# Graphs 4 and 5 of a two-layer graph attention kernel: the last output steps on VectorE in place of ScalarE and GpSimd

## The edit

The output of unit 2 (graphs 4 and 5) takes the form that units 3 and 4 have. On VectorE Ynb2 becomes Yc2 and Ye2, each of two operations of 128x256; Yn2 leaves ScalarE, and Yg2 and Yo2 leave GpSimd. The store of unit 2 waits for VectorE.

```diff
-ALONE = 3
+ALONE = 2
 ACT_ORDER
-    ... oTe3 oTe4 Mae3 Mbe3 Mbe4 Mae4 Yn2
+    ... oTe3 oTe4 Mae3 Mbe3 Mbe4 Mae4
 DVE_ORDER
-    ... On3 On4 Ynb1 Ov3 Ov4 Yb2 Yst2 ob3 Ynb2
-    Yb3 Yst3 Yb4 Yst4 Yc3 Ye3 Yc4 Ye4
+    ... On3 On4 Ynb1 Ov3 Ov4 Yb2 Yst2 ob3 Yc2
+    Ye2 Yb3 Yst3 Yb4 Yst4 Yc3 Ye3 Yc4 Ye4
 POOL_ORDER
-    ... ob2 Yp0 Yg0 Yo0 Yp1 ob4 Yg1 Yp2 Yo1 Yg2 Yp3
-    Yp4 Yo2
+    ... ob2 Yp0 Yg0 Yo0 Yp1 ob4 Yg1 Yp2 Yo1 Yp3 Yp4
```

More of the change, by code:

```diff
@@ L48 @@
     Gh13 Gh14 Gh15 P2e0 Oe0 Ru1 Nh4 Re1 Wn12 Ru2 We12 Re2 Wh12 Wn13 Wn14 We13 We14 P2e2 On1 We15 Wh14 Mae0 Oe1 Wh15
-    Oe2 oTe1 oTe2 Yn0 Nh6 Ru3 Nh7 Re3 Mbe1 Mae1 Ru4 Re4 P2e3 P2e4 Mbe2 Oe3 Oe4 Yn1 oTe3 oTe4 Mae3 Mbe3 Mbe4 Mae4 Yn2
+    Oe2 oTe1 oTe2 Yn0 Nh6 Ru3 Nh7 Re3 Mbe1 Mae1 Ru4 Re4 P2e3 P2e4 Mbe2 Oe3 Oe4 Yn1 oTe3 oTe4 Mae3 Mbe3 Mbe4 Mae4
 """.split()
@@ L56 @@
     Gl14 Gl15 Nd3 Nh3 On0 Nd4 Ov0 Rm1 Nd5 Rr1 Rp1 oTe0 Nh5 P2e1 Rm2 Wv12 Rr2 Rp2 Wv13 Wh13 Mbe0 Wn15 Wv14 Wv15 On2
-    Ov1 ob1 Ov2 Yb0 Yst0 Ynb0 Nd6 Nd7 Rm3 Rr3 Rp3 Rm4 Mae2 Rr4 Rp4 Yb1 Yst1 On3 On4 Ynb1 Ov3 Ov4 Yb2 Yst2 ob3 Ynb2
-    Yb3 Yst3 Yb4 Yst4 Yc3 Ye3 Yc4 Ye4
+    Ov1 ob1 Ov2 Yb0 Yst0 Ynb0 Nd6 Nd7 Rm3 Rr3 Rp3 Rm4 Mae2 Rr4 Rp4 Yb1 Yst1 On3 On4 Ynb1 Ov3 Ov4 Yb2 Yst2 ob3 Yc2
+    Ye2 Yb3 Yst3 Yb4 Yst4 Yc3 Ye3 Yc4 Ye4
 """.split()
@@ L61 @@
     LNp0 whL2 LNp1 whL0 whL1 LNp2 woL0 woL1 woL2 woL3 LNp3 LNp4 Sp0 xb3 Sp1 Hl3 xb2 xb0 Sp2 Hl4 Sp3 xb1 Wl0 Wl1 xb4
-    Sp4 Wl2 Wl3 Sp5 Sp6 Sp7 Wl4 Wl5 Wl6 Wl7 Wl11 ob0 Wl12 Wl13 Wl14 Wl15 ob2 Yp0 Yg0 Yo0 Yp1 ob4 Yg1 Yp2 Yo1 Yg2 Yp3
-    Yp4 Yo2
+    Sp4 Wl2 Wl3 Sp5 Sp6 Sp7 Wl4 Wl5 Wl6 Wl7 Wl11 ob0 Wl12 Wl13 Wl14 Wl15 ob2 Yp0 Yg0 Yo0 Yp1 ob4 Yg1 Yp2 Yo1 Yp3 Yp4
 """.split()
```

## The program it belongs to

```python
h = jnp.maximum(_layernorm(x, axis=-1), 0.0)
...
ffn = jnp.maximum(out @ w1 + b1, 0.0) @ w2 + b2
y = ffn + out
mu = jnp.mean(y, axis=-1, keepdims=True)
var = jnp.var(y, axis=-1, keepdims=True)
return (y - mu) / jnp.sqrt(var + LN_EPS) * ln_gamma + ln_beta
...
x = x + _L0_gnn_ref(h, adj, ...)
```

## Where the time went without the edit

| what | value |
|---|---|
| median of 3 runs (lowest, highest) | 125.2 us (124.86, 125.2) |
| profiled execution: its time, its span | 125.33 us, 123.5 us |
| spans of the eight cores | 121.0 to 123.5 us |
| granted TensorE clock, die 0 and die 1 | 0.954, 0.948 |
| busy: PE, DVE, ACT, POOL | 90%, 75%, 61%, 49% |

### One profiled run, no edit

How to read it: one execution, slowest core, us unless ns; L and a number is a source line. 1 busy time by engine, 2 the same in 40 slices (tenths; PEclk the granted TensorE clock), 3 DMA queues, 4 the chain that set the end, 5 groups by cost and what they waited for, 6 DMA issues and landing times. The chain is left out here.

```text
span 123.5 us, 2185 instructions; the slowest of 8 cores (121.0 to 123.5 us)
## 1 busy us (share of the span) xinstructions
PE 111.5 (90%) x724; PEld 96.1 (78%) x724; DVE 92.9 (75%) x225; ACT 75.0 (61%) x202; POOL 61.0 (49%) x62
## 2 busy tenths in 40 slices
PE   6969999997999999999999999999999999999100
PEld 2349657566899998999999998999989998879000
DVE  4248543999989999999869946878489945787870
ACT  4251227996989969959599407176958167374300
POOL 3143928875999876345344210040447445059670
PEclk9998559999999999999999999999999999999955
DMA  1689998300000000000000000000000001100205
GB/s 49 152 221 303 364 182 236 94 3 0 3 0 0 0 5 0 0 0 5 0 0 0 0 5 0 0 0 3 3 5 0 3 0 36 49 5 0 85 0 170
DMA packets 6587, 6.11 MB, mean 50 GB/s; under 512 B 816, under 2 KB 6448, under 8 KB 6576
## 3 DMA queue, kind: packets, MB, share of 16 engines
q1 hardware_dynamic: 6576, 5.97, 17.6%
HBM read 4.92 MB, written 1.05 MB: 48 GB/s over the span
## 5 line engine op out<-in xcount | busy, mean ns | idle before, releaser
L1098 POOL TENSOR_TENSOR h_l<-elu_out,h_h 128x512 fp32r<-128x512 f32 x13 | 16.9, 1305 | 19.0 <-ACT h_h L784 13.8
L590 PE MATMUL bank<-wout_h,h_h 128*128 128x256 f32 x64 | 18.9, 295 | 0.0
L592 PE MATMUL bank<-wout_h,h_l 128*128 128x256 f32 x64 | 18.1, 283 | 0.0
L591 PE MATMUL bank<-wout_l,h_h 128*128 128x256 f32 x64 | 18.1, 283 | 0.0
L458 PE MATMUL bank<-g_h,wheads_h 128*128 128x256 f32 x48 | 13.9, 289 | 0.0
L459 PE MATMUL bank<-g_l,wheads_h 128*128 128x256 f32 x48 | 13.6, 283 | 0.0
L460 PE MATMUL bank<-g_h,wheads_l 128*128 128x256 f32 x48 | 13.6, 282 | 0.0
L920 DVE SCALAR_TENSOR_TENSOR elu_out<-elu_exp,bank 128x512 f32<-128x512 f32 x16 | 10.7, 682 | 3.4 <-ACT elu_exp L717 3.2
L692 ACT ACTIVATE z<-z,z_shift 128x128 f32<-128x128 f32 x32 | 12.4, 397 | 0.1
L591 PEld LDWEIGHTS bank<-wout_l,h_h 128*128 128x128 f32 x64 | 12.2, 191 | 0.2
L590 PEld LDWEIGHTS bank<-wout_h,h_h 128*128 128x128 f32 x64 | 12.2, 191 | 0.2
(11 more groups left out here) (126 smaller groups left out, 308.2 us busy)
## 6 DMA issues: line engine op xcount, KB each, us to landing
z<-in_L_gnn_W_heads_dram SPq DMA_DIRECT2D x4, 256.0 KB, 6.6
elu_out<-in_L_gnn_W_out_dram SPq DMA_DIRECT2D x2, 512.0 KB, 8.6
x_in<-in_x_dram SPq DMA_DIRECT2D x3, 256.0 KB, 8.2
out_dram<-z SPq DMA_DIRECT2D x3, 256.0 KB, 2.2
z<-in_W_heads_T_dram SPq DMA_DIRECT2D x2, 256.0 KB, 6.8
w_f<-in_L_gnn_w_dram SPq DMA_DIRECT2D x2, 256.0 KB, 9.8
x_in<-in_x_dram SPq DMA_DIRECT2D x2, 128.0 KB, 4.2
ao_all<-in_L_gnn_a_out_dram SPq DMA_DIRECT2D x1, 256.0 KB, 8.6
```

The costliest lines, as they stand in the source:

```text
L590: pe.matmul(psum, h1_h[:, p % 2, head, o, cols], wo_h[:, k, :], start=(k == 0), stop=False)
L591: pe.matmul(psum, h1_h[:, p % 2, head, o, cols], wo_l[:, k, :], start=False, stop=False)
L592: mm = pe.matmul(psum, h1_l[:, p % 2, head, o, cols], wo_h[:, k, :], start=False, stop=(k == KH - 1))
L1098: pool.tensor_tensor(place, value, high_part.bitcast(F32), ALU.subtract).then_inc(done["pool"], 1)
```

## On the chip

The kernel now needs 1.2% less time.

| | before | after |
|---|---|---|
| median | 125.2 us (10 runs) | 123.53 us (9 runs) |
| lowest | 124.72 us | 123.24 us |
| ratio to the kernel before, 95% interval | | 0.9875 [0.9851, 0.9899] |
| profiled execution: time, span of its slowest core | 125.33, 123.5 us | 123.36, 121.6 us |
| busy: PE, DVE, ACT, POOL | 90%, 75%, 61%, 49% | 91%, 77%, 61%, 48% |

By the medians the kernel became 1.67 us faster, by the ratio 1.25%, which is 1.56 us. The two differ because a few disturbed executions on one side or the other are left out of the ratio.

The account below looks back on a forecast made before the run. The prediction took VectorE's list, then the stores, to bound the kernel's end. Added operations +1.0, unblocked last operation -0.8, earlier rstd -0.45 and shorter tail -1.2 gave -1.45 us: 123.8 us, range 123.0 to 124.7.

Parts of the forecast that it names:

- VectorE's list sets the end of the compute, and the stores follow: Kernel's end, after TensorE is done near 114.7 us: VectorE's operations, ending at 119.84 us, set the end, then the stores.
- The tail shrinks by 1.2 us: Last stores: the last follows VectorE at once instead of 0.65 us later and lands alone, about 2.2 instead of 2.8 us.
- A GpSimd operation of 1.26 us blocks VectorE's: VectorE's last operation: 1.31 us where its twin took 0.48; without GpSimd's residual of graphs 4 and 5, 0.8 us back.
- the forecast's other case: GpSimd's residual of graphs 2 and 3 blocks nothing on VectorE; the time would be 122.9 us.
- Without the gamma product ahead of it, rstd of graph 6 comes in time: GpSimd, near the end: without the gamma product of graphs 4 and 5, the 0.45 us wait for rstd goes.
- The four new operations delay graph 6's sum by 1.0 us: VectorE before graph 6's sum: four 0.48 us operations, the last two behind GpSimd's residual; start moves from 114.22 to near 115.2.
- The sum: Whole kernel: +1.0 - 0.8 - 0.45 - 1.2 = -1.45 us, so 123.8 us.
- The way to the slower side: GpSimd's rstd and residual hold graph 6's sum until about 116.5 us, stores land as late: +1.05 us, 126.2; slower 0.03.

## Looking back

### Why the prediction was right, and which terms were off

The main cause of the gain is the tail, the time from the end of VectorE's last operation to the end of the kernel's span, in which the last stores land. It fell from 3.66 to 2.15 us on the slowest cores. With all of the changed compute kept and only the store of graphs 4 and 5 held until VectorE's last operation, the kernel took 0.9992 of the time before, in place of 0.9875. So 1.17 of the 1.25% (about 1.46 of 1.56 us) came from that store leaving early. The reverse agrees: the old compute with a store of that size sent early took 0.9896. VectorE's end, 0.39 us sooner in the two traces, is the smaller part; in the times it is not clear of the noise. The forecast weighed the two alike: 1.2 of its 1.45 us was the tail.

Forecast were 123.8 us, from 123.0 to 124.7; measured were 123.53 us. The steps of the forecast follow, each with what was found.

- **VectorE's list sets the end of the compute, and the stores follow.** Right. In all six kernels the last store was issued behind VectorE's last operation, and the span ran 2.1 to 4.4 us beyond it.
- **The tail shrinks by 1.2 us: the last store issued 0.6 us nearer to VectorE's end, and landing in 2.2 instead of 2.8 us.** The mechanism was right and the term too small. The issue was right: 0.66 us behind VectorE's end before (120.5 - 119.84), 0.1 or less after. The landing was mis-sized: alone, the last store landed in 1.7 us, and before in up to 2.9. So the tail went from 3.66 us to 2.15 on the slowest cores, 1.5 us. The 2.2 us is the median over the three stores of 256 KB, read as if it held for the last store, which has 128 KB and in the kernel before never ran alone.
- **A GpSimd operation of 1.26 us blocks VectorE's, so that dropping the last one gives back 0.8 us.** Right: 1.31 us became 0.48, and 0.49 where the old kernel was run without GpSimd's gamma product and residual of graphs 4 and 5. Leaving out GpSimd's residual of graphs 2 and 3 in the changed kernel showed the same block: VectorE's pair beside it went from 1.88 to 0.87 us. So the forecast's other case, that this residual blocks nothing (122.9 us), is ruled out. SBUF is the memory on the chip that the engines compute from. The Trainium skill, in "SBUF — State Buffer", section "SBUF: two separate sides", states the rule: a VectorE instruction with two SBUF inputs contends with a GpSimd instruction that reads SBUF, and whichever starts first keeps the pair of ports that they share for the whole instruction. For the 128x512 products and sums the traces agree: the tiny 128x2 bias took 1.22 us beside such an operation, and 0.16 us elsewhere.
- **Without the gamma product ahead of it, rstd of graph 6 comes in time: -0.45 us.** Right, somewhat too large: from the start of graph 6's centring ((y - mean) * gamma) to the start of its end operation (times rstd, plus residual) it took 0.92 us before (116.64 to 117.56) and 0.56 after (117.44 to 118.00), so 0.36 us. 0.56 us is still longer than the 0.47 of the centring itself.
- **The four new operations delay graph 6's sum by 1.0 us.** Right in kind, 0.2 us too large: 0.81 us (114.22 to 115.03). The residual of graphs 2 and 3 ended at 114.42 us and not at 114.55. The delay is the price of the added arithmetic, as forecast: the residual blocks VectorE in both kernels, the bias before (1.22 us) and the pair after (1.88 us), and behind it the changed kernel still has about two of its four operations to do. Beside the old kernel run without GpSimd's work on graphs 4 and 5, whose VectorE list has the bias in place of the four, the changed kernel's VectorE took 0.76 us longer for the same stretch. The block itself costs the changed kernel about 1.0 us: with the residual left out that stretch fell from 7.36 to 6.34 us.
- **The sum.** Forecast +1.0 - 0.8 - 0.45 - 1.2 = -1.45 us; the traces of the slowest cores give +0.81 - 0.83 - 0.36 - 1.5 = -1.9 us, and the medians of the time -1.67 us. The forecast's 0.27 us from the median is thus closer than its terms were: by the traces the added work was forecast 0.2 us too dear and the tail 0.3 us too cheap. The tail is also not one number: before, it ran from 3.0 to 4.0 us over the cores, so one execution's slowest core does not fix this term to 0.1 us.
- **The way to the slower side** had GpSimd's rstd and its residual both cut in between VectorE's four operations. The rstd did not: the first pair ran through beside it in 0.87 us, as long as where nothing else stood beside it. And the stores did not land as late as before, the other half of that case.

### What to carry to other kernels

When stores are issued in order from one queue, look at when the last bytes become ready and at how many stores become ready together: a result that finishes late on a slower engine holds back every store behind it. Here 384 KB waited for one 1.5 us GpSimd operation. Before moving elementwise work to GpSimd at the end of a kernel, look for the VectorE operation with two SBUF inputs that will start beside it, as it can wait for the whole GpSimd operation, and all behind it in VectorE's list wait too (here 1.0 us for a residual of 128x512). To price a wait or a tail, take the record of the same size in the same situation and not a median over sizes.

### What the runs showed of the hardware

- A last store of 128 KB alone landed 1.7 to 2.0 us after its issue, and the span ended 2.1 to 2.3 us behind VectorE's end on all cores of four kernels. Three stores together (512 KB) landed in 2.0 to 3.1 us each over the cores of two kernels, and the slices show them as one block at about 350 GB/s; their issues took 0.37 to 0.47 us each, one after another.
- That block was not the same on all cores of one run: in the kernel before, the tail was 3.0 us on cores 0 and 1 and 3.7 to 4.0 us on cores 4 to 7, with the rate falling to about 200 GB/s towards its end on core 4. With the store held back in the changed kernel, the longer tails (4.1 and 4.4 us) were on cores 4 and 5 alone, the others at 3.3 to 3.4. What caused that was not tried.
- GpSimd's power operation (128x1 or 128x2, 0.56 to 0.80 us) did not hold back VectorE's operations with two SBUF inputs: beside it a pair took 0.87 us and a single one 0.48. In these cases a VectorE operation was already running when the power operation began, and the power took a little longer than elsewhere (128x2: 0.80 us and not 0.69). By the rule of the Trainium skill told above (the pair is held for the whole instruction), the next VectorE operation would have waited if the power held the pair for the rest of its recorded time; no such wait is in the rows, and the measurement decides. How long the power holds the pair is not shown.
- GpSimd's residual of 128x512 took 1.26 us where VectorE was idle at its start, and longer where a VectorE operation with two SBUF inputs was already running: 1.39 us in the changed kernel and 1.53 us in the kernel before. So GpSimd, when it comes second, seems to wait too; no run tried this alone.
